# TensorE's order in attention by a static reckoning of ScalarE's progress, norm rates half a step behind the statistics, reciprocal and routing in parts

### What is the reference?

```python
x = x + attn(layernorm(x))                      # 16 heads of 64
x = x + moe(layernorm(x))

# attn
q, k, v = x @ Wq, x @ Wk, x @ Wv                # q, k with rope
scores = einsum("bhtd,bhsd->bhts", q, [k; lk]) / 8
scores = where(s < (t // 16 + 1) * 16 or latent, scores, -inf)
out = (softmax(scores) @ [v; lv]) @ W_out

# moe
top_vals, top_idx = top_k(x @ Wg, 2)            # weights: softmax of the two
for e in range(8):                              # hidden size 2048
    out += ((silu(x @ W1[e]) * (x @ W2[e])) @ W3[e]) * weight[e]
```

### Which lines change?

`program()` picks each next event of TensorE by a running estimate (`Pace`) of where TensorE and ScalarE stand: a score where the pS bank is reckoned free, else a value product whose probabilities are reckoned ready, else an item; up to four units may stand between score and value product, where there were two to four in pairs. R and V projections alternate. The norm's Ln and Exp on ScalarE become an event "LS" of their own: for tiles 20 to 79 it comes half a step after the statistics, and "OS" takes the same out of "O". The V copies of three of four row tiles go from VectorE to ScalarE. The reciprocal of the softmax sums is done in four column parts ("NR") with the product ("NA") behind them, one event after each score. The routing's VectorE work is cut into RA, RB, EZ, WZ, P, PB and PC.

```diff
@@ proj @@
-        out += [("R", i, g, tt + 1, 0), ("R", i, g, tt + 1, 1), ("V", i, g, tt, 0), ("V", i, g, tt, 1)]
+        out += [("R", i, g, tt + 1, 0), ("V", i, g, tt, 0), ("R", i, g, tt + 1, 1), ("V", i, g, tt, 1)]
...
+class Pace:
+    JOB = {"R": 1.85, "V": 1.85, "T": 0.55, "O": 1.85, "T2": 0.55, "G": 0.3, "LAT": 0.45, "P": 0.2, "IT": 0.4}
+    HOP, SWITCH, SCORE, VALUE, EXP = 0.13, 0.1, 0.06, 0.115, 0.185
+    def __init__(self):
+        self.pe = self.act = self.free = 0.0
+        self.exp, self.ready, self.value_at = {}, {}, {}
+        self.tile = None
+    def turn(self, kind):
+        if self.tile != kind and "S" in (self.tile, kind):
+            self.pe += self.SWITCH
+        self.tile = kind
+    def score(self, n, w, masked):
+        self.pe = max(self.pe, self.exp.get(n - 2, 0.0) + self.HOP)
+        self.turn("S")
+        self.pe += self.SCORE * w
+        self.act = max(self.act, self.pe + 0.3, self.value_at.get(n - 4, 0.0) + self.HOP) + 0.17 + self.EXP * w
+        self.exp[n] = self.act + 0.11
+        self.ready[n] = self.exp[n] + (0.45 if masked else 0.0)
+    def value(self, n, w, last):
+        self.pe = max(self.pe, self.ready[n] + self.HOP, self.free)
+        self.turn("V")
+        self.pe += self.VALUE * w
+        self.value_at[n] = self.pe + 0.17
+        if last:
+            self.act = max(self.act, self.pe + 0.3) + 1.16
+            self.free = self.pe + 1.8
+    def job(self, k):
+        self.turn("V")
+        self.pe += self.JOB.get(k, 0.0)
+    def pick(self, n, behind, late, early):
+        if n is None and early:
+            return "J"
+        s = max(self.pe, self.exp.get(n - 2, 0.0) + self.HOP) if n is not None and len(behind) < 4 else None
+        v = max(self.pe, self.ready[behind[0][3]] + self.HOP, self.free) if behind else None
+        if late:
+            return "S" if s is not None and s <= self.pe + 0.01 and self.act - self.pe < 0.9 else "J"
+        if s is not None and s <= self.pe + 0.15:
+            return "S"
+        if v is not None and v <= self.pe + 0.15:
+            return "AV"
+        if early and self.act - self.pe > 0.9:
+            return "J"
+        if s is None or v is None:
+            return "AV" if s is None else "S"
+        return "S" if s <= v else "AV"
...
         if s == 16 * i + 15:
             yield ("N", i, pr)
+            after.extend([("NR", i, pr, c) for c in range(4)] + [("NA", i, pr)])
...
-                more.append((0.02, (0.95, 0.95, 0.7)[g], [("T", x) for x in range(first, last)]))
+                hi = (0.95, 0.95, 0.7)[g]
+                half = 0.5 * (hi - 0.02) / (last - first)
+                more.append((0.02, hi, [("T", x) for x in range(first, last)]))
+                more.append((0.02 + half, hi + half, [("LS", x + 2) for x in range(first, last)]))
...
-            for x in range(0, len(units), 2):
-                now = units[x:x + 2]
-                for u in now:
+            due = list(units)
+            while due or todo:
+                now = done / total
+                late = bool(todo) and todo[0][0] < now - 0.1
+                early = bool(todo) and (todo[0][0] < now + 0.2 or not due)
+                choice = ck.pick(n if due else None, behind, late, early)
+                if choice == "S":
+                    u = due.pop(0)
                     yield ("S", n) + u
+                    ck.score(n, weigh(u), u[2] >= 16 * u[0])
+                    if u[2] >= 16 * u[0]:
+                        yield ("M", n) + u
                     behind.append(u + (n,))
                     n += 1
                     done += weigh(u)
-                for u in now:
-                    if u[2] >= 16 * u[0]:
-                        yield ("M", n - len(now) + now.index(u)) + u
-                while todo and (todo[0][0] < done / total):
-                    yield from item(todo.pop(0)[1])
+                    if after:
+                        yield after.pop(0)
+                elif choice == "AV":
+                    u = behind.pop(0)
+                    ck.value(u[3], weigh(u[:3]), u[2] == 16 * u[0] + 15)
+                    yield from finish(u)
+                else:
+                    it = todo.pop(0)[1]
+                    ck.job(it[0])
+                    yield from item(it)
                     yield from kv()
-                while len(behind) > 2:
-                    yield from finish(behind.pop(0))
-            while todo:
-                yield from item(todo.pop(0)[1])
-                yield from kv()
     while behind:
         yield from finish(behind.pop(0))
+    yield from after
...
-                if k == "L":
+                if k == "LS":
                     n = ev[1]
...
+                elif k == "V" and ev[2] < 3:
+                    mv, i, g, tt, a, b, kb = ev[1:]
+                    if mv < 2:
+                        a_.wait_ge(S["g_ms"], 4)
+                    else:
+                        a_.wait_ge(S[f"st_v{mv % 2}"], 16 * (mv // 2))
+                    a_.wait_ge(S["p_v"], 2 * mv + a + 1)
+                    src = PJ[b][:, :].rearrange("p (b x a d) -> p b x a d", b=2, x=2, a=2)
+                    for x in range(2):
+                        dst = vext[mv % 2][:, x, 2 * a:2 * a + 2, :].rearrange("p b (a d) -> p b a d", d=64)
+                        c = a_.copy(dst[:, :, 0:3:2, :], src[:, :, x, :, :])
+                    c.then_inc(S[f"pj{b}"], 1)
...
+                elif k == "NR":
+                    i, pr, c = ev[1:]
+                    x = 8 * i + pr
                     v.wait_ge(S["d_n"], x + 1)
                     v.wait_ge(S["a_n"], x + 1)
-                    v.reciprocal(dn[:, :], dn[:, :]).then_inc(S["d_rc"], 1)
-                    v.wait_ge(S["d_rc"], x + 1)
+                    v.reciprocal(dn[:, 128 * c:128 * (c + 1)], dn[:, 128 * c:128 * (c + 1)]).then_inc(S["d_rc"], 1)
+                elif k == "NA":
+                    i, pr = ev[1:]
+                    x = 8 * i + pr
+                    v.wait_ge(S["d_rc"], 4 * (x + 1))
...
```

More of the change, by code:

```diff
@@ L139, in item @@
             if n == 0:
-                yield ("L", 0)
-                yield ("L", 1)
+                for x in range(2):
+                    yield ("L", x)
+                    yield ("LS", x)
                 yield ("LN", 0)
@@ L151, in item @@
                 yield ("L", n + 2)
+                if n < 20:
+                    yield ("LS", n + 2)
             yield ("T", n) + pj.one()
@@ L180, in item @@
             yield it + pj.one()
-        else:
+        elif k != "LS" or it[1] < 80:
             yield it
@@ L208, in program @@
     behind = []
+    after = []
+    ck = Pace()
     def weigh(u):
@@ L240, in program @@
                     j = 4 * (i - 1) + x
-                    for y, it in enumerate((("O", j, 0), ("O", j, 1), ("N2", j), ("T2", j), ("G", j))):
+                    for y, it in ((0, ("O", j, 0)), (1, ("O", j, 1)), (1.5, ("OS", j)), (2, ("N2", j)), (3, ("T2", j)),
+                                  (4, ("G", j))):
                         more.append((0.04 + 0.1 * x + 0.03 * y, 1.0, [it]))
-                more.append((0.55, 1.0, [("RA", i - 1)]))
-                more.append((0.65, 1.0, [("P", i - 1)]))
-                more.append((0.78, 1.0, [("IT", i - 1)]))
+                for at, it in ((0.53, "RA"), (0.57, "RB"), (0.61, "EZ"), (0.65, "P"), (0.66, "WZ"), (0.70, "PB"),
+                               (0.74, "PC"), (0.80, "IT")):
+                    more.append((at, 1.0, [(it, i - 1)]))
             if i < 3 or g < 3:
@@ L265, in program @@
                     done += weigh(u)
-                for u in now:
-                    if u[2] >= 16 * u[0]:
-                        yield ("M", n - len(now) + now.index(u)) + u
-                while todo and (todo[0][0] < done / total):
-                    yield from item(todo.pop(0)[1])
-                    yield from kv()
-                while len(behind) > 2:
-                    yield from finish(behind.pop(0))
-            while todo:
-                yield from item(todo.pop(0)[1])
-                yield from kv()
+                    if after:
[8 more added lines that the diff above has]
+                    yield from item(it)
+                    yield from kv()
     while behind:
         yield from finish(behind.pop(0))
+    yield from after
     def close(j):
-        return [("O", j, 0), ("O", j, 1), ("N2", j)]
+        return [("O", j, 0), ("O", j, 1), ("OS", j), ("N2", j)]
     last = {1: close(12) + close(13),
@@ L289, in program @@
             7: [("RA", 3)],
-            9: [("P", 3)],
-            10: [("GX", 1, 0)],
-            11: [("GX", 1, 1)],
+            8: [("RB", 3)],
+            9: [("EZ", 3), ("P", 3)],
+            10: [("GX", 1, 0), ("WZ", 3), ("PB", 3)],
+            11: [("GX", 1, 1), ("PC", 3)],
             12: [("IT", 3)],
@@ L935, in _ @@
                     i, b, kb = ev[1:]
-                    pe.wait_ge(S["d_rt"], 18 * (i + 1))
```

(23 more changed lines are left out.)

### Where does the old version spend its time?

The page is one execution under the profiler, slowest core; times in us unless marked ns, Lnnn a source line. Parts: engine busy times, 40 slices in busy tenths (PEclk is TensorE's granted clock), DMA queues, the critical chain, the costliest instruction groups (busy, mean ns, idle before and its releaser), DMA issues.

```text
span 3089.7 us, 68977 instructions; the slowest of 8 cores (3040.5 to 3089.7 us)
## 1 busy us (share of the span) xinstructions
PE 2504.9 (81%) x24086; PEld 1561.1 (51%) x24118; DVE 1537.3 (50%) x2752; ACT 1656.7 (54%) x2374; POOL 422.4 (14%) x521
## 2 busy tenths in 40 slices
PE   3567687788888788888988888876998999999982
PEld 2334343333334333333333333236888889988882
DVE  4567675565555544333432232134564564655645
ACT  2223243455656567676677778964454554554541
POOL 1111111001001000000200001002212212222203
PEclk8788898899999999999999999998999999999996
DMA  6555744335535335432422325930989989988949
GB/s 162 116 163 156 203 140 145 119 127 174 164 101 169 115 120 159 155 109 77 151 88 91 94 88 119 204 90 26 148 153 170 154 153 162 162 157 150 178 113 318
DMA packets 251257, 436.03 MB, mean 141 GB/s; under 512 B 26153, under 2 KB 147113, under 8 KB 250928
## 3 DMA queue, kind: packets, MB, share of 16 engines
q0 software_dynamic: 149648, 200.84, 33.3%
q1 hardware_dynamic: 101280, 230.79, 24.6%
HBM read 449.82 MB, written 116.39 MB: 183 GB/s over the span
## 4 chain that ended last, share of the span: by engine, by line
PE 50%; DMA 13%; issue 12%; ACT 12%; DVE 11%; POOL 1%; ACTq 0%; DVEq 0%; SPq 0%; another core or an unknown queue 0%; POOLq 0%
ACT probs L1046 10%; PE pAV L900 8%; PE PJ L842 8%; DMA w_sb<-w 8%; PE pS L974 7%; PE PJ L850 6%; PE pS L879 6%; PE pS L988 4%; PE pAV L974 3%; PE pAV L988 3%; DVE st L1121 2%; PE PJ L910 2%; DVE dn L1190 2%; PE PJ L953 2%; DVE tt L1139 1%
## 5 line engine op out<-in xcount | busy, mean ns | idle before, releaser
L1046 ACT ACTIVATE probs<-pS 128x1024 bf16<-128x1024 f32 (+3 forms) x1280 | 1065.2, 895 | 438.5 <-PE pS L879 430.2
L900 PE MATMUL pAV<-probs,vr 128*128 128x512 bf16 (+3 forms) x2560 | 603.4, 358 | 0.7 <-DVE probs L1178 0.6
L879 PE MATMUL pS<-qT,kr 64*128 64x512 bf16 (+3 forms) x2560 | 416.5, 358 | 159.6 <-ACT probs L1046 135.8
L974 PE MATMUL pS<-xT,w_sb 128*128 128x0 bf16 x5632 | 366.0, 221 | 40.6 <-issue 24.0
L879 PEld LDWEIGHTS pS<-qT,kr 64*128 64x128 bf16 x2560 | 119.3, 94 | 489.1 <-issue 477.3
L974 PEld LDWEIGHTS pS<-xT,w_sb 128*128 128x128 bf16 x5632 | 330.5, 99 | 51.0 <-issue 47.6
L900 PEld LDWEIGHTS pAV<-probs,vr 128*128 128x128 bf16 x2560 | 214.0, 99 | 264.9 <-issue 119.7
L1139 DVE TENSOR_TENSOR tt<-PJ,tab 128x1024 bf16<-128x1024 f32 x160 | 195.5, 1223 | 282.9 <-PE PJ L842 272.0
L1178 DVE TENSOR_TENSOR probs<-probs,mask 128x256 bf16<-128x256 bf16 x512 | 147.2, 292 | 360.8 <-ACT probs L1046 358.0
L842 PE MATMUL PJ<-xnT,wk_sb 128*128 128x512 bf16 x1024 | 264.4, 406 | 53.7 <-ACT xnT L1029 23.0
L850 PE MATMUL PJ<-wv_sb,xnT 128*128 128x256 bf16 x2048 | 260.2, 283 | 58.2 <-DVE xto L1157 39.2
(11 more groups left out here) (149 smaller groups left out, 2504.2 us busy)
## 6 DMA issues: line engine op xcount, KB each, us to landing
w_sb<-w POOLq DMA_DIRECT2D x64, 1024.0 KB, 27.8
vr<-v_scr SPq DMA_DIRECT2D x160, 384.0 KB, 4.4
kr<-k_scr SPq DMA_DIRECT2D x160, 256.0 KB, 3.6
xs<-xt SPq DMA_DIRECT2D x64, 512.0 KB, 4.9
w_sb<-w POOLq DMA_DIRECT2D x16, 2048.0 KB, 43.1
y_scr<-ysb SPq DMA_DIRECT2D x128, 256.0 KB, 7.3
v_scr<-vext POOLq DMA_DIRECT2D x64, 384.0 KB, 3.4
k_scr<-kab POOLq DMA_DIRECT2D x64, 256.0 KB
```

What stands on the lines that cost most here:

```text
L879: m = pe.matmul(pS[n % 2][:, hh, off:512], kr[c % NKV][hs, ks], qt[hs, pr % 2, off:512])
L900: m = pe.matmul(pAV[:, hh, off:512], vr[c % NKV][:, s % 8, 64 * hh:64 * hh + 128], probs[n % 4][:, hh, off:512], start=False, stop=(s == 1 ...
L974: m = pe.matmul(pUV[slot][:, x, :].shape_from_register(sr[gg]), w[:, kc, 128 * fc:128 * (fc + 1)], xT[:, kc, 512 * gg:512 * (gg + 1)].shap ...
L1046: a_.activation(probs[n % 4][:, :, off:512], pS[n % 2][:, :, off:512], AF.Exp, scale=SCALE).then_inc(S["a_e"], 1)
```

### What were the times without the change?

| what | value |
|---|---|
| time, median of 3 | 3109.38 us (3108.81 to 3257.34) |
| the profiled execution's time, its span on the slowest core | 3091.28 us, 3089.7 us |
| spans of the 8 cores | 3040.5 to 3089.7 us |
| busy: TensorE matmul, ScalarE, VectorE | 2504.9 us (81%), 1656.7 us (54%), 1537.3 us (50%) |
| chain that ended last | TensorE 50%, DMA 13%, issue 12%, ScalarE 12%, VectorE 11% |
| TensorE busy, granted clock, 150 to 300 us | 104.78 of 150 us, 0.87 |
| TensorE busy, granted clock, 1200 to 1400 us | 172.54 of 200 us, 0.96 |
| TensorE and ScalarE busy, 1800 to 2000 us | 173.10 and 164.37 of 200 us |

### Did it help?

The edit saved 5.9% of the run time.

The changed kernel takes 2939.82 us (median of 4 runs) against 3119.80 us for the kernel before on the same chip: ratio 0.9409, 95% interval 0.9317 to 0.9501.

What follows compares the result with a forecast made beforehand. Attention was taken as bound by TensorE and ScalarE releasing each other in turn, neither full. Gains of 85, 30, 15 and 10 us less 25 us of fill gave about 115 us less: 2995 us, range 2915 to 3075.

Steps and rivals of the forecast that it cites:

- the 134 us that scores waited for exponentials: Attention: starting each score when its buffer is reckoned free should remove most of this TensorE wait; 85 us counted.
- more alternation: Attention, TensorE: switching more often between scores and value products was estimated to cost 25 us of extra fill.
- bad case: Attention: single scores cost 0.17 us extra on each of 640 pairs; about 3215 us with nothing gained, 3160 with half.
- The norm rate half a step behind: Attention, ScalarE: the later rate should return some 15 us, most of its 272.7 us wait for statistics lying off the path.
- Reciprocal and routing in parts: Attention, VectorE: cutting both into parts should free masks and banks earlier, perhaps 10 us.
- V copies on ScalarE and alternating projections: Attention: three quarters of VectorE's V copies moved, R and V alternating; some 30 of the V projections' 58.2 us wait returned.
- The danger named: Attention: static reckoning drifts from the real clock, binding TensorE to a waiting order; slower by over 2% given 0.06.

### Why the direction was right and the terms were not

The forecast was 2995 us (2915 to 3075), from 115 us less; the kernel took 2939.82 us, about 180 us less, and attention alone 189 us less. The direction, the place (all in attention) and the range held. The sizes of the terms did not, and some waits and TensorE's clock were missing from the sum. That the time still fell into the range, 25 us above its lower end, owes something to a range of 160 us.

**Main cause: the reckoned order of TensorE.** Before, in the third group of queries, four attention units and one projection took 5.67 us, with ScalarE idle for 1.90 of them; after, 5.25 us, with 1.47 us idle and no gap on TensorE. The kernel before with this order alone took 3031.94 us (ratio 0.9761) and 88 us less in attention; the changed kernel without it took 2993.48 us (0.9623 against 0.9409) and 71 us more. So the order is worth 71 to 88 of the 189 us, the largest single part but not the whole. It is not the finer alternation by itself: a fixed order of one score, due items, one value product took 2997.04 us, level with the old fixed order. That fixed order had the scores' wait for exponentials down to 7.1 us as well; what it did not have is work for TensorE at the start of a head pair, where it stood 56.4 us in all against 5.1, and it ran more at the lower clock (78 us of TensorE's busy time in groups 1 to 3, against 7). The reckoning may also keep four units between score and value product where that order kept two, and no run separates the two.

**Where the time came from.** In groups 1 to 3, which lost 173 us (means of cores 0 to 3), TensorE's idle time fell from 246 to 56 us. Its busy time at the lower clock, 1.2 GHz, fell from 107 to 7 us, worth some 45 us by the two lengths of four value products (1.04 us at the upper level, 1.89 at the lower). Alternation cost some 63 us more of matmul time at equal clock. That is 190 + 45 - 63, about 172 us; the two last are estimates.

**Term by term.**

- Of the 134 us that scores waited for exponentials, 85 were counted. The wait fell to 7.0 us, so 127 went, but only with the other parts in place: with the order alone 73.4 us stayed, 70 of them beside ScalarE's stands at norm rates.
- For more alternation 25 us of extra fill were counted. Too small: some 63 us in groups 1 to 3 by the estimate above. In pairs, two units took 1.50 us; alternating, one took 0.86, which is 0.11 us more a unit. The prediction's own figure for its bad case, 0.17 us on each of 640 pairs, is 109 us, so the sum allowed for about a quarter of the pairs only, while the order alternates nearly everywhere. The Trainium skill, "TensorEngine Tiling (Array Packing)", section "Key Properties", says that a change of tiling mode drains TensorE; scores use 64 rows and value products 128, and the trace agrees as far as each alternating unit takes 0.11 us more.
- The norm rate half a step behind was to return 15 us, since most of ScalarE's 272.7 us at the rates lay beside the path. This missed by a factor of nearly three. With the rates directly behind the statistics again, attention took 41 us more, ScalarE waited 180.7 us there instead of 59.7, and the scores' wait rose from 7.0 to 52.5 us. For some 140 of the 180.7 us the next unit's score was already finished: an exponential that could have run stood behind a rate whose statistics were not there, and TensorE stood behind the exponential.
- Reciprocal and routing in parts were to return 10 us. With the reciprocal whole, and directly behind the copies of the sums, attention took 29 us more. Whole, it holds VectorE for 3.353 us, 32 times, and it came back as 2.0% of the chain of 150 to 1800 us, 33 us.
- V copies on ScalarE and alternating projections were to return 30 us of the V projections' 58.2. That wait did fall by 30 us, to 27.9, but not by this: with both undone the kernel took 2925.55 us (0.9429, inside the interval of after). The V projections then waited 39.7 us and the K projections 33.6, against 27.9 and 53.4; the wait moved from one to the other. Most of it stands behind VectorE's transposed-row copies (`xto`), which did not move.
- Not in the sum: the first value product of a head pair waited 33.9 us for the copies of the last pair's results and sums, and now 5.1; output projections and transposes waited 24.6 and 21.5 us, and now 12.9 and 8.6. Against it, value products now wait 20.1 us, mostly for masks, before 0.7. Nor was TensorE's clock in the sum, some 45 us.
- The danger named, a reckoning that drifts until the order is a wait of its own, did not show in groups 1 to 3. In group 0 something like it does: with the old order back that group took 435 us, 20 us less than after. About half is idle time (145 against 154 us, with the projections' waits for `xto` 14 us shorter), the rest busy time (291 against 302). Why the old order serves those copies better was not tried.

**What adds up and what does not.** Undone one at a time, order, rates, reciprocal and V parts give back 71, 41, 29 and 9 us of attention, 150 of 189; the 9 are within the noise. The 39 us left are the routing in parts, which was not tried alone, and what the parts do for each other. One such joint effect is seen: `Pace` charges ScalarE nothing for norm rates, so the reckoned order is only kept when ScalarE is not held up by them, and with the order alone 70 of the 73.4 us of waits that stayed lay beside ScalarE's stands at the rates.

### What carries over to other kernels?

Where two engines release each other in turn and neither is full (here TensorE 81 to 87% and ScalarE 52 to 77% busy in groups 1 to 3), look at one period of the timeline: if the fixed order makes both idle in it, an order reckoned from measured durations can fill one of them. Here TensorE's idle time fell from 243.5 of 1580 us to 53.5 of 1412. Then look at the seams, here the start of a head pair: plain alternation removed the waits inside a period just as well, and lost at the seams. Before ordering, clear the in-order engine of work that waits for a third engine: the rates kept ScalarE busy for some 33 us, and their place cost 41. Busy shares do not tell what relief is worth: on VectorE, about half idle, taking the V copies away brought nothing, while cutting the 3.35 us reciprocal and placing it later brought 29 us.

### What did the runs show of the hardware that was not expected?

VectorE's reciprocal of 128x512 float32 took 3353 ns and of 128x128 took 918 ns, so 6.3 ns a column ((3353 - 918) / 384) and about 0.1 us fixed; a copy of 512 columns out of PSUM took 0.69 us. Four parts cost only 0.32 us more than the whole (4 x 918 - 3353).

The granted clock rose with TensorE's idle time gone: in groups 1 and 2 of core 5 from 0.92 and 0.96 to 0.98 and 1.00, so more of those stretches ran at the upper of the two levels, 2.4 GHz. Before, on that core, nine of the 13 falls to 1.2 GHz in groups 2 and 3 began within 2 us of the start of a head pair, where TensorE had just stood, mostly for 2 to 3 us; after, those waits are under 0.8 us and there is no fall in these groups. So on these rows a wait of TensorE could cost more than its own length. No run separates the clock; from the busy time at each level it is some 45 of the 173 us that groups 1 to 3 lost, and some 22 of the 47 us that they lost again with the rates back behind the statistics.

The stage behind attention, whose work no edit changes, took between 1014 and 1051 us on the mean of cores 0 to 3 over these kernels, with no order that follows the edits. Differences of one per cent between whole times should be read beside the attention's own length.
